# Pairwise comparisons, later register loads, and one gathered tile in 96 fetched by SyncE: a graph network kernel

## The diff under test

The group loop now runs in cycles of 12 groups (8 cycles, and the rest of the groups written out). The two comparisons of a half, 4 tiles each, become four of 2 tiles each, and TensorE waits per pair of tiles. VectorE loads its register bases behind the comparisons of the second half, where it did so at the start of a step. In each cycle GpSimd leaves out the last tile of one group; SyncE fetches the 128 rows of that tile one at a time, 12 per group behind its other loads, each by a node number loaded into a register, into `row_tile`, and copies this tile to `h_src` in one DMA.

```diff
--- before.py
+++ after.py
@@ -56,6 +56,9 @@
 LOW = 2048.0
 EARLY = 19
 EPS = 1e-5
+CYCLE = 12
+CYCLES = (GROUPS - 5) // CYCLE
+ROWS_AT_ONCE = 12
 RAW = 2
 RAW_VARIANCE, RAW_STEPS = 6, 12
 
@@ -64,7 +67,7 @@
 C_SELF = MUL ** -0.5
 
 
-def build(nc, x, src, dst, first, pair_first, sh, rad, w1, w2, w3, bias12, b3, wself, ident, spread, out):
+def build(nc, x, src, dst, first, pair_first, row_src, sh, rad, w1, w2, w3, bias12, b3, wself, ident, spread, out):
     h_table = nc.dram_tensor("h_table", (COLS, F), F32, kind="Internal").ap()
     msg_table = nc.dram_tensor("msg_table", (GROUPS, P, TG * F), F32, kind="Internal").ap()
     ctx = ExitStack()
@@ -90,6 +93,7 @@
         rad_sb = packed[32:32 + 2 * NB, 0:2048].rearrange("p (s n) -> p s n", s=4)
         w1_sb = packed[32:32 + 2 * NB, 2048:2048 + P]
         first_sb = packed[64:65, 0:TILES // 2].bitcast(I32)
+        row_sb = packed[96:97, 0:CYCLES * P].bitcast(I32)
         lane_table = sb("lane_table", [P, TILES, 2], FP16)
         key_table = sb("key_table", [P, TILES, 2], FP16)
         place_table = sb("place_table", [P, 1, TILES], FP16)
@@ -126,6 +130,7 @@
         raw_stat = work[:, 3 * RAW * TG * F:3 * RAW * TG * F + 4 * RAW * TG].rearrange("p (k t) -> p k t", k=4)
         t01 = sb("t01", [P, 2, TH, MUL], F32)
         agg_sb = sb("agg_sb", [P, F], F32)
+        row_tile = sb("row_tile", [P, F], F32)
         parts_early = sb("parts_early", [P, EB, PARTS], FP16)
         h_early = sb("h_early", [P, EB, F], F32)
         shared = sb("shared", [P, 4, BLOCKS, 1], FP16)
@@ -180,6 +185,10 @@
         b3_step = sem("b3_step")
         b3_rows_landed = sem("b3_rows_landed")
         h_stored = sem("h_stored")
+        row_list_landed = sem("row_list_landed")
+        rows_fetched = sem("rows_fetched")
+        row_tile_copied = sem("row_tile_copied")
+        row_tiles_ready = sem("row_tiles_ready")
         h_turned = sem("h_turned")
         h_t_copied = sem("h_t_copied")
         self_ready = sem("self_ready")
@@ -251,19 +260,29 @@
         HALF_STEPS = 14
         CENTRED_STEP = 3
 
+        row_tiles = [0, 1]
+
         def every_group(eng, step, split=None, step_after=None):
 
+            inner = CYCLE // 4
+
+            def cycles(of, start, end):
+
+                with eng.Fori(start, end) as i:
+                    row_tiles[0] = i
+                    with eng.Fori(0, inner) as j:
+                        row_tiles[1] = j + 1
+                        for k in range(1, 5):
+                            of(CYCLE * i + 4 * j + k, k % 4, inner * i + j + 1 + k // 4, False, False)
             step(0, 0, 1, True, False)
-            rounds = (GROUPS - 2) // 4
-            with eng.Fori(0, SPLIT_ROUNDS if split else rounds) as i:
-                for k in range(1, 5):
-                    step(4 * i + k, k % 4, i + 1 + k // 4, False, False)
             if split:
+                cycles(step, 0, SPLIT // CYCLE)
                 split()
-                with eng.Fori(SPLIT_ROUNDS, rounds) as i:
-                    for k in range(1, 5):
-                        (step_after or step)(4 * i + k, k % 4, i + 1 + k // 4, False, False)
-            for g in range(4 * rounds + 1, GROUPS):
+                cycles(step_after or step, SPLIT // CYCLE, CYCLES)
+            else:
+                cycles(step, 0, CYCLES)
+            row_tiles[:] = CYCLES, 1
+            for g in range(CYCLE * CYCLES + 1, GROUPS):
                 step(g, g % 4, g // 4 + 1, False, g == GROUPS - 1)
 
         def bases_of(engine, pair, n):
@@ -272,8 +291,10 @@
                 first_sb[0:1, bass.ds(pair, n)], engines=[engine], min_val=0, max_val=N,
                 skip_runtime_bounds_check_because="destinations are node numbers, and the padding's is N")[1]
 
-        def landed(g, use):
-
+        def landed(g, slot, use):
+
+            if slot == 3:
+                return 16 * (TG * CYCLE // 4 - 1) * row_tiles[0] + 16 * TG * row_tiles[1]
             filled = isinstance(g, int) and g == GROUPS - 1
             return 16 * TG * use - (16 * EMPTY if filled else 0)
 
@@ -332,6 +353,7 @@
                 sp.dma_start(to, fr).then_inc(weights_landed, 16)
             sp.dma_start(b3_f[:, 0, :], b3).then_inc(weights_landed, 16)
             sp.dma_start(first_sb, pair_first).then_inc(weights_landed, 16)
+            sp.dma_start(row_sb, row_src).then_inc(row_list_landed, 16)
             sp.dma_start(src_all, src).then_inc(edges_landed, 16)
             sp.dma_start(dst_all, dst).then_inc(edges_landed, 16)
             sp.dma_start(first_bc, first.partition_broadcast(P)).then_inc(edges_landed, 16)
@@ -345,15 +367,30 @@
                 for j in range(3):
                     sp.dma_start(b3_rows[64 * half + j:64 * half + j + 1, :], b3_parts[:, j, :]).then_inc(b3_rows_landed, 16)
 
-            def loads(g, slot, use, first_step, last):
-                load(g + 4, slot, True)
-            loads(0, 0, 1, True, False)
-            rounds = (GROUPS - 6) // 4
-            with sp.Fori(0, rounds) as i:
-                for k in range(1, 5):
-                    loads(4 * i + k, k % 4, i + 1, False, False)
-            for g in range(4 * rounds + 1, GROUPS - 4):
-                loads(g, g % 4, 1, False, True)
+            sp.sem_inc(row_tiles_ready, 1)
+            sp.wait_ge(row_list_landed, 16)
+            sp.wait_ge(h_stored, 16)
+
+            def fetch_rows(cycle, start, end):
+
+                nodes_of = nc.values_load_multi_w_load_instructions(
+                    row_sb[0:1, bass.ds(cycle * P + start, end - start)], engines=[mybir.EngineType.SP], min_val=0,
+                    max_val=N - 1, skip_runtime_bounds_check_because="sources are node numbers")[1]
+                for k, node in enumerate(nodes_of):
+                    sp.dma_start(row_tile[start + k:start + k + 1, :], h_table[bass.ds(node, 1), :]).then_inc(rows_fetched, 16)
+
+            load(4, 0, True)
+            with sp.Fori(0, CYCLES) as i:
+                for k in range(1, CYCLE):
+                    load(CYCLE * i + k + 4, k % 4, True)
+                    fetch_rows(i, (k - 1) * ROWS_AT_ONCE, min(k * ROWS_AT_ONCE, P))
+                target = CYCLE * i + CYCLE + 3
+                load(target + 1, 0, True)
+                sp.wait_ge(hv_sh1_ready, target - 3)
+                sp.wait_ge(rows_fetched, 16 * P * i + 16 * P)
+                sp.dma_start(h_src[:, 3, TG - 1, :], row_tile[:, :]).then_inc(row_tile_copied, 16)
+                sp.wait_ge(row_tile_copied, 16 * i + 16)
+                sp.sem_inc(row_tiles_ready, 1)
             with sp.If(general(sp)):
                 sp.wait_ge(messages_stored, 16 * GROUPS)
                 sp.wait_ge(ones_ready, 1)
@@ -402,7 +439,15 @@
                     pool.wait_ge(scaled_ready, g - 3)
                 gather(slot, use, TG - EMPTY if last else TG, first_step)
 
-            fetch_groups(pool, fetch_sources)
+            for g in range(4):
+                fetch_sources(g, g, 1, True, False)
+            with pool.Fori(0, CYCLES) as i:
+                for k in range(4, CYCLE + 4):
+                    pool.wait_ge(hv_sh1_ready, CYCLE * i + k - 3)
+                    pool.wait_ge(scaled_ready, CYCLE * i + k - 3)
+                    gather(k % 4, 3 * i + k // 4 + 1, TG - 1 if k == CYCLE + 3 else TG, False)
+            for g in range(CYCLES * CYCLE + 4, GROUPS):
+                fetch_sources(g, g % 4, g // 4 + 1, False, g == GROUPS - 1)
             with pool.If(general(pool)):
                 nc.gpsimd.iota(iota_all, pattern=[[1, ACOLS]], base=0, channel_multiplier=0,
                                allow_small_or_imprecise_dtypes=True).then_inc(iota_all_ready, 1)
@@ -484,9 +529,9 @@
             def count_pairs(g, half, first_step):
 
                 pairs = (2 * half, 2 * half + 1)
-                pe.wait_ge(lanes_ready, 2 * g + half + 1)
-                pe.wait_ge(keys_ready, 2 * g + half + 1)
                 for pair in pairs:
+                    pe.wait_ge(lanes_ready, 4 * g + pair + 1)
+                    pe.wait_ge(keys_ready, 4 * g + pair + 1)
                     if not (first_step and pair < 2):
                         pe.wait_ge(shared_staged, 4 * g + pair - 1)
                     for t in (2 * pair, 2 * pair + 1):
@@ -669,7 +714,9 @@
                 if first_step:
                     act.wait_ge(raw_step, RAW_STEPS)
                 else:
-                    act.wait_ge(sources_landed[slot], landed(g, use))
+                    act.wait_ge(sources_landed[slot], landed(g, slot, use))
+                    if slot == 3:
+                        act.wait_ge(row_tiles_ready, row_tiles[0] + 1)
                     act.wait_ge(products_ready, 2 * g - 1)
                 nc.scalar.copy(lhs_s[:, slot % 2, :, 2, :], h_src[:, slot, :, 0:MUL]).then_inc(scalars_copied, 1)
                 act.wait_ge(sh_landed[slot], 16 * use)
@@ -849,7 +896,7 @@
                 ins.then_inc(raw_step, 1)
                 dve.wait_ge(raw_step, n_raw[0])
```

(34 more changed lines are left out.)

## What the kernel has to compute

```python
h = jnp.maximum(_layernorm(x), 0.0)
# layer 0: a tensor product, with weights from a small MLP per edge
w = silu(silu(edge_radial @ W1 + b1) @ W2 + b2) @ W3 + b3          # (E, 256)
hs_e, hv_e = h[:, :8][src], h[:, 8:].reshape(-1, 8, 3)[src]
m0 = ALPHA * (einsum('eu,euw->ew', hs_e * sh0, W00) + INV_SQRT3 * einsum('eui,ei,euw->ew', hv_e, sh1, W110))
m1 = ALPHA * (einsum('eu,ei,euw->ewi', hs_e, sh1, W01) + einsum('eui,euw->ewi', hv_e * sh0, W10))
x = x + h_self + segment_sum(concat(m0, m1), dst) / 4
# layer 1: the mean of the neighbours
h = jnp.maximum(_layernorm(x), 0.0)
x = x + segment_sum(h[src], dst) / maximum(degree, 1)
```

## The kernel as it stood

| | |
|---|---|
| time, median of 3 (lowest, highest) | 1093.2 us (1091.31, 1105.17) |
| the profiled execution: time, span | 1088.93 us, 1087.0 us |
| busy share PE, DVE, ACT, POOL | 86%, 85%, 68%, 73% |
| granted TensorE clock, mean | 0.987 |
| packets of POOL's queue (software_dynamic) | 25792, 13.26 MB |
| packets of the other queue (hardware_dynamic) | 43312, 8.15 MB |
| shares of the chain that ended last | DVE 35%, issue 26%, POOL 19%, DVEq 10%, PE 7%, ACT 1%, DMA 1% |

### Profiler output for the unedited kernel

The page is one execution under the profiler, slowest core; times in us unless marked ns, Lnnn a source line. Parts: engine busy times, 40 slices in busy tenths (PEclk is TensorE's granted clock), DMA queues, the critical chain, the costliest instruction groups (busy, mean ns, idle before and its releaser), DMA issues.

```text
span 1087.0 us, 26617 instructions
## 1 busy us (share of the span) xinstructions
PE 930.5 (86%) x5807; PEld 419.7 (39%) x5807; DVE 927.8 (85%) x2358; ACT 739.8 (68%) x3068; POOL 793.3 (73%) x812
## 2 busy tenths in 40 slices
PE   5788888988898888888988888888789888988878
PEld 2333333433343333333433333333333333333338
DVE  7788888889888988898889888888888898888784
ACT  4476766767676767676777676676667777777760
POOL 7777777777777777777777777777777777777720
PEclk9899999999999999999999999999899999999999
DMA  5111111111111111111111111111111111111101
GB/s 104 17 21 20 19 17 19 18 18 17 19 19 17 18 19 19 19 17 19 19 19 17 19 19 18 18 19 18 18 19 19 19 17 19 19 19 17 17 6 18
DMA packets 69136, 21.79 MB, mean 20 GB/s; under 512 B 53806, under 2 KB 67104, under 8 KB 69104
## 3 DMA queue, kind: packets, MB, share of 16 engines
q0 software_dynamic: 25792, 13.26, 8.2%
q1 hardware_dynamic: 43312, 8.15, 4.1%
HBM read 20.52 MB, written 0.81 MB: 20 GB/s over the span
## 4 chain that ended last, share of the span: by engine, by line
DVE 35%; issue 26%; POOL 19%; DVEq 10%; PE 7%; ACT 1%; DMA 1%; POOLq 0%; SPq 0%; ACTq 0%
POOL h_src L395 19%; DVE hot L870 7%; DVE work L907 6%; DVE counts L941 6%; DVEq L271 5%; DVE t L925 4%; DVE agg_sb L948 2%; DVE hv_sh L882 2%; PE ps L575 2%; PE ps L511 2%; PE ps L503 1%; DVEq L941 1%; PE ps L480 1%; DVE cur L862 1%; DVE work L932 1%
## 5 line engine op out<-in xcount | busy, mean ns | idle before, releaser
L395 POOL DMA_INDIRECT h_src<-h_table,idx_sb x790 | 775.0, 981 | 240.7 <-issue 237.4
L503 PE MATMUL ps<-work,hot 128*40 128x344 f32 x1616 | 275.9, 461 | 1.2 <-ACT hot L665 0.4
L480 PE MATMUL ps<-w_sb,y 64*128 64x256 f32 x1616 | 212.0, 383 | 0.0
L658 ACT ACTIVATE hot<-iota_w,cur 128x40 f32<-128x40 f32 x808 | 200.5, 331 | 0.0
L907 DVE TENSOR_TENSOR work<-ps,lhs 128x768 f32<-128x768 f32 x202 | 192.3, 952 | 8.9 <-PE ps L503 8.7
L912 DVE TENSOR_TENSOR work<-ps,lhs 128x768 f32<-128x768 f32 x202 | 191.1, 946 | 0.0
L677 ACT ACTIVATE lhs<-h_src,sh_sb 128x32 f32<-128x32 f32 x808 | 182.3, 312 | 0.0
L626 ACT ACTIVATE y<-ps,b_sb 128x256 f32<-128x256 f32 x202 | 84.6, 470 | 139.7 <-PE ps L436 139.7
L686 ACT CAST counts<-ps 128x275 f32 x404 | 162.0, 401 | 11.0 <-PE ps L493 5.6
L480 PEld LDWEIGHTS ps<-w_sb,y 64*128 64x128 f32 x1616 | 156.8, 192 | 16.2
L870 DVE TENSOR_TENSOR hot<-iota_k,key_table 128x1200 f16<-128x1200 f16 x202 | 156.7, 776 | 0.0
(11 more groups left out here) (134 smaller groups left out, 798.3 us busy)
## 6 DMA issues: line engine op xcount, KB each, us to landing
h_src<-h_table,idx_sb POOLq DMA_INDIRECT x790
packed<-rad SPq DMA_DIRECT2D x101, 32.0 KB
idx_sb<-src SPq DMA_DIRECT2D x101, 4.0 KB
sh_sb<-sh SPq DMA_DIRECT2D x101, 16.0 KB
counts<-src SPq DMA_DIRECT2D x1, 404.0 KB, 3.3
counts<-dst SPq DMA_DIRECT2D x1, 404.0 KB, 3.9
counts<-first SPq DMA_DIRECT2D x1, 404.0 KB, 5.1
h_table<-counts SPq DMA_DIRECT2D x1, 400.0 KB, 4.7
```

Of the source, the lines that this page charges most:

```text
L395: nc.gpsimd.indirect_dma_start(to, None, table, bass.IndirectOffsetOnAxis(ap=idx_sb[:, slot, t:t + 1], axis=0)).then_inc(sources_landed[sl ...
L480: m = nc.tensor.matmul(tpw_ps[:, half, t * NTP:(t + 1) * NTP], y2[q, slot % 2, edges:edges + P], w3_sb[q, :], start=False, stop=(k == 1))
L503: m = nc.tensor.matmul(agg_ps[t % 2 * UPPER:t % 2 * UPPER + WG, :], oh_w[:, t, :], terms[:, t, 0:MV], start=(t < 2), stop=(t >= TG - 2))
L658: m = nc.scalar.activation(oh_w[:, t, :], iota_w[:, :], ACT.Abs, scale=-1.0, bias=cur[:, slot % 4, t:t + 1])
```

## Timing with the edit

The kernel now needs 1.0% less time.

The changed kernel takes 1081.5 us (median of 4, 1078.63 to 1085.2) against 1092.26 us (1089.45 to 1105.17); the ratio is 0.990, 95% interval 0.9869 to 0.9932. That is 10.8 us less, well clear of noise and inside 2%. In the profiled executions the difference is 8.5 us.

A forecast was written before the change was run, and what follows sets the result against it. GpSimd's gather stream was taken to bound the kernel: 1093.2 us, less 10.3 for fewer gathers, less 10 for halved comparisons, plus 2 for a stall, gives 1075 us, range 1060 to 1092.

The forecast's parts named there:

- What bounds the kernel is GpSimd's gather stream: GpSimd: its 790 gathers, 1.286 us apiece with hardly a pause, were taken to set the kernel's time.
- 8 gathers fewer, 10.3 us: GpSimd's gathers: one in 96 is taken away, 8 in all at 1.286 us, so 10.3 us off.
- Halved comparisons, 10 us by shorter stretches of the gathers: Gathers waiting for VectorE's comparisons lose some 32 us in all; halves should halve the wait, credited as 10 us.
- One stall of the gathers for late indices, 2 us: First groups: SyncE's index loads come later and may stall gathers once, taking 2 us off the gain.
- VectorE, 0.3 us per group for the additional instructions and 0.6 back: VectorE's loop: four more instructions cost 0.3 us per group; register loads running under the comparisons give about 0.6 back.
- counts only if it gets slower: VectorE's loop, close behind GpSimd: claimed to matter only if slowed; expected to gain 0.3 us per group.
- A row at 0.65 us of SyncE: SyncE: each row with its register load takes 0.65 us; 12 groups need 101 us against 123, so it fits.
- The slow side: SyncE at 0.9 us a row: 12 groups take 133 us, ending near 1175 us; chance of slower 0.10.

## Looking back

### Why the prediction was right, and where it missed

The main cause of the 10.8 us is that the kernel has two limits that end within a few microseconds of each other, and the change moves both. One is GpSimd's gather stream: 790 gathers at 1.286 us with no real pause, 10.29 us for the 8 of a group, but with a lead at the start. The other is the loop of the other engines, 9.93 us a group before, which catches up with the gathers only in the middle of the kernel (the first gather in the chain of waits starts at 568 us of 1087). The change ends the gather stream 8.7 us earlier and shortens the loop to 9.76 us a group.

Taking 8 gathers off the stream without VectorE's changes gave 1096.4 us beside 1090.5, since the loop then took 10.11 us a group. VectorE's changes without the 8 gathers gave 1087.9 us beside 1090.5, though the loop could go at 9.67. Both together gave 1081.5 beside 1092.3. With every eighth gather left out altogether, so that gathers bind nowhere, VectorE's changes were worth 17.5 us (1079.7 to 1062.2). The effects do not add: each part alone is hidden behind the limit that the other part moves. The kernel before was timed in each series of measurements and its median moved between 1089.7 and 1092.3, which is much less than what fails to add.

In the table, "rows and cycles alone" is the changed kernel with VectorE's comparisons and register loads as before; "rows in SyncE's wait" has SyncE fetch its 12 rows ahead of its wait for the directions' buffer; "cycles of 12 alone" is the kernel before with only the nested loop; "7 gathers of 8" leaves the eighth tile of a group ungathered. The loop is measured over 24 groups from about 83 us on, where gathers still lead.

| kernel | time, us (before beside it) | loop, us a group | last gather starts | from there to the end |
|---|---|---|---|---|
| before | 1092.3 | 9.93 | 1040.4 | 46.6 |
| changed | 1081.5 (1092.3) | 9.76 | 1031.7 | 46.8 |
| rows and cycles alone | 1096.4 (1090.5) | 10.11 | 1035.3 | 60.2 |
| VectorE's changes alone | 1087.9 (1090.5) | 9.67 | 1038.7 | 44.7 |
| changed, rows in SyncE's wait | 1076.2 (1090.5) | 9.76 | 1027.4 | 46.7 |
| cycles of 12 alone | 1091.8 (1089.7) | 9.93 | 1042.4 | 47.0 |
| 7 gathers of 8 | 1079.7 (1089.7) | 9.86 | 1009.1 | 68.7 |
| 7 of 8, VectorE's changes | 1062.2 (1090.5) | 9.69 | 993.4 | 67.1 |

The last column tells whether the gather stream reaches the end of the kernel or leads there by far: it is 45 to 47 us in the first case, 60 and more where only the loop is left as a limit. In the changed kernel, and with its rows in SyncE's wait, the two limits meet at the end. From 940 us on ScalarE waits for gathers 2.3 and 0.6 us in these two and 12.6 us in the kernel before.

Point by point:

- "What bounds the kernel is GpSimd's gather stream": right for the kernel before, and for the changed kernel up to about 760 us. Behind a block of other work near 770 us no gather stands in the changed kernel's chain, and the loop carries it to the end. Moving SyncE's rows out of the way of one index load, in the first 75 us of a kernel of 1080, gave 1076.2 us, 5.3 less than the changed kernel, and in the traces a stream 5.8 us shorter and a span 4.4 us shorter; that gain is there by group 72 of 101. The Trainium skill, Perfetto Trace Analysis, section Identifying the Most-Contended Engine, takes occupancy as the sign of the bottleneck for Vector, Scalar and GpSimd and says to optimize the highest first. Here the order by that sign misleads: GpSimd is at 73% and VectorE at 85% in the kernel before, because the 0.30 us that stand before nearly every gather count as idle. Yet leaving out every eighth gather gave 10 us, and VectorE's changes alone 3.
- 8 gathers fewer, 10.3 us: right for the stream, by which it was priced. 8 undisturbed gathers are 10.0 us, and the first and last starts of the stream bear it out. The kernel gets it only together with VectorE's changes.
- Halved comparisons, 10 us by shorter stretches of the gathers: this step failed. The idea behind it, that a gather waits until a running comparison ends, holds: of 56 gathers that started with over 0.2 us left of a comparison of keys, 52 were stretched by what was left less 0.13 us (within 0.02 us). The stretches in the loop did get shorter, none above 0.34 us where there had been 29 above 0.4 and up to 0.62. But the comparisons together last no less (1.25 us for a half's four, 1.12 for its two), and more gathers started under one: 85 of that kind, each 0.19 us longer on average, against 56 at 0.35. The total fell by 3.9 us, not 10. One row was misread on the way. The longest gather, 1.746 us, was taken for one that meets a comparison, but it starts before the loop, at 27.77 us, and the first comparison starts at 43.37 us; it runs beside other VectorE instructions of 1.0 us. The longest in the loop is 1.56.
- One stall of the gathers for late indices, 2 us: the mechanism was right and the size was not; it was 5.2 us, because all twelve register loads and rows of a group go ahead of the next index load, at the one time when GpSimd leads by all its buffers.
- VectorE, 0.3 us per group for the additional instructions and 0.6 back: right in both. From the start of the first comparison of a half to the end of the last it takes 1.25 us where it took 1.12, 0.26 a group. VectorE's pauses fell from 1.01 us a group to 0.50 (0.44 with VectorE's changes alone), 0.51 to 0.57 back. The loop gained 0.26 us a group by VectorE's changes alone (9.93 to 9.67), and 0.17 with seven gathers of eight (9.86 to 9.69).
- VectorE's loop "counts only if it gets slower": too weak. That the rows might slow the loop was put at nothing. They slow it by 0.17 us a group, so VectorE's gain was needed to cash the 8 gathers; without it the kernel was slower than before. With VectorE's changes the rows cost 0.09 us a group (9.67 to 9.76).
- A row at 0.65 us of SyncE: 5.20 / 12 + 1.31 / 12 = 0.54 us. The slow side, SyncE as the limit at 0.9 us a row, did not come. (1.31 us is the time from the end of the directions' issue to the first row, put down to the 12 register loads.)

The forecast of 1075 us was 6.5 us low and its range of 1060 to 1092 held the time. The miss is the stretch term, 6 us, and the stall, 3 us. By the traces the sum was 9.6 us too favourable. That the time missed by less is luck of the measurement: the medians lie 10.8 us apart where the profiled executions lie 8.5 apart, and the sum began at 1093.2 where the median before came out at 1092.3.

### What to carry to other kernels

Before pricing a change, count the rate of every engine's stream with the pauses that nothing can use, not its busy share, and add the lead that it starts with. Where two streams would end within a per cent of each other, test the parts together as well as alone, since each alone can show nothing or a loss. A stall of a stream that never pauses again can be paid nearly in full however early it happens (5.5 us of GpSimd near 68 us, 4.4 us of the span), so put additional DMA issues of another queue into its waits and never ahead of the loads that feed the stream. Cutting an instruction that blocks another engine shortens the longest block, but the total falls only if the blocking time does.

### What the runs showed of the hardware

An indirect DMA of GpSimd takes 0.94 us of GpSimd's time undisturbed and is stretched when it meets a comparison of VectorE (TENSOR_TENSOR, both inputs in SBUF, f16). Of 103 gathers of the loop stretched by over 0.04 us in the kernel before, 88 overlap a comparison; 201 of the 673 others overlap one too, so an overlap alone is not enough. What counts most is the start. Of 56 gathers that start with over 0.2 us left of a comparison of keys, 52 are longer by what is left less 0.13 us (within 0.02 us), and in the changed kernel 82 of 85. The 56 make 19.5 of the 24.9 us of stretch in the loop of the kernel before. A hit in the kernel before, VectorE and GpSimd:

```profile
120.73 0.42 DVE L870 TENSOR_TENSOR hot<-iota_k,lane_table 128x512 f16<-128x512 f16 x1
121.06 0.78 DVE L870 TENSOR_TENSOR hot<-iota_k,key_table 128x1200 f16<-128x1200 f16 x1
121.76 0.18 DVE L956 TENSOR_TENSOR packed<-packed,ps 32x40 f32 x1
```

```profile
121.20 1.45 POOL L395 DMA_INDIRECT h_src<-h_table,idx_sb  x1 [0.30 <-issue]
```

The comparison ends 0.64 us after the gather's start, and the gather is 0.51 longer. With comparisons of 0.46 us the longest stretch was 0.34 in the changed kernel and 0.32 with VectorE's changes alone, and it stayed at 0.62 where the comparisons were whole (rows and cycles alone): the longest stretch follows the length of one comparison, about 0.13 us short of it. The Trainium skill, SBUF — State Buffer, section Who interferes with whom, says that a VectorE instruction with two SBUF inputs contends with a GpSimd instruction that reads SBUF, and calls the contention for the port pair that the two share an exclusive lock. The stretches of the gathers, which read their indices from SBUF, fit this, up to 0.62 us beside a comparison of 0.78 us. The same section infers that a `tensor_tensor` leaves descriptor generation alone. Here a `tensor_tensor` stretches an indirect DMA all the same; whether it holds up the reading of indices or the descriptors, these rows don't tell.

A row of 128 bytes with its address from a register costs SyncE 0.43 us to issue in the first group (12 in 5.20 us) and 0.40 in the next (12 in 4.81 us), and by estimate 0.11 us for the register (12 loads in 1.31 us). The median gather took 0.944 to 0.945 us with and without these rows beside it.
